# A graph-attention stack with layer 1 moved into the masks' memory, and the next graph's layer 0 set beside it

### What is the reference?

```python
def _L0_gnn_ref(x, adj, W1, a1, W2, a2):        # 8 heads of 32, then one head of 128
    h = jnp.einsum('bnf,hfd->bhnd', x, W1)
    f1 = jnp.einsum('bhnd,hd->bhn', h, a1[:, :D]); f2 = jnp.einsum('bhnd,hd->bhn', h, a1[:, D:])
    e = jax.nn.leaky_relu(f1[..., :, None] + f2[..., None, :], ALPHA)
    att = jax.nn.softmax(jnp.where(mask[:, None, :, :], e, NEG), axis=-1)
    hp = jax.nn.elu(jnp.einsum('bhij,bhjd->bhid', att, h))
    xc = hp.transpose(0, 2, 1, 3).reshape(B, N, H * Dh)
    h2 = jnp.einsum('bnk,kc->bnc', xc, W2)      # the kernel's layer 1, from here on
    ...                                         # the same attention with one head, elu
    return jax.nn.elu(hp2) + x
# _L1_gnn_ref, _L2_gnn_ref: one head of 128 (the kernel's layers 2 and 3)
def _L3_gnn_ref(...):                           # the kernel's layer 4, over all graphs
    w = _masked_row_softmax(adjT)
    region = _batch_norm(jnp.matmul(jnp.matmul(w, features), kernel_1) + bias_1, gamma_1, beta_1)
    people = jnp.matmul(jnp.transpose(w, (0, 2, 1)), region)
    return _batch_norm(jnp.matmul(people, kernel_2) + bias_2, gamma_2, beta_2)
h = jnp.maximum(_layernorm(x, axis=-1), 0.0)
x = x + _L0_gnn_ref(h, adj, ...)                # and so on with the other three
```

### What was edited?

Layer 1's tiles, values and results all lie in the masks' memory (64 bytes larger), with three tiles in the ring in place of four, and its third accumulator is a bank of its own. Layer 1 has its own small buffers (sums, mean, factors), so that layer 0 of the next graph no longer shares them. The transposes of the adjacency go through the three `late` banks in turn, and `tps` is gone. The first broadcast of a graph's rows now waits for layer 1's epilogue of the graph before. Four small buffers of the tail move into `late.Un`. The order of the steps is new on TensorE, ScalarE and VectorE.

```diff
 pe (from L tp 3 on)
-L tp 3, A head 2 1, L proj 3, A head 3 0, L bc 3, A head 3 1, A head 4 0,
-A head 4 1, L wt 3 0, L wt 3 1, L wt 3 2, L wt 3 3, A head 5 0, A head 5 1, A head 6 0, A head 6 1,
-L tp 4, L gproj, A head 7 0, A head 7 1, L gagg 0, L gagg 1, A tp 1 0, L gagg 2, L gagg 3, L gagg 4,
-L gagg 5, L gagg 6, L gagg 7, A tp 1 1, A proj 1, L gstat, A bc 1, L gq, A rows 1, L gout, A mean 1,
-C tr 0, A wt 1 0, C tr 1, A wt 1 1, C tr 2, A wt 1 2, C tr 3, A wt 1 3, C tr 4, C tp 0, C proj 0,
-C rows 0, C tr 5, C tr 6, C tr 7, C mean 0
+L tp 3, A head 2 1, L proj 3, L bc 3, A head 3 0, L wt 3 0, L wt 3 1, L wt 3 2,
+A head 3 1, L wt 3 3, A head 4 0, A head 4 1, A head 5 0, A head 5 1, L tp 4, L gproj, A head 6 0,
+A head 6 1, L gagg 0, L gagg 1, L gagg 2, L gagg 3, L gagg 4, L gagg 5, A head 7 0, L gagg 6, L gagg 7,
+A head 7 1, L gstat, A tp 1 0, L gq, L gout, A tp 1 1, C tr 0, A proj 1, A bc 1, C tr 1, A rows 1,
+A mean 1, C tr 2, C tr 3, A wt 1 0, A wt 1 1, A wt 1 2, C tp 0, A wt 1 3, C tr 4, C proj 0, C rows 0,
+C tr 5, C tr 6, C tr 7, C mean 0
 dve (its end)
-C ln 0 0, C ln 0 1, A rows 1, C lin 0, A rng 1, A arg 1, L gcut1 1,
-A val 1, L gcut2 1, A wt 1 0, A wt 1 1, A wt 1 2, A wt 1 3, L gend, A post2 1 0, A post2 1 1, C rows 0,
-C rng 0, A post3 1 0, C arg 0, A post3 1 1, C val 0 0, C cut1 0, C degrees
+C ln 0 0, C ln 0 1, A rows 1, A rng 1,
+A arg 1, L gend, A val 1, C lin 0, A wt 1 0, A wt 1 1, A wt 1 2, A wt 1 3, C rows 0, A post2 1 0,
+A post2 1 1, C rng 0, A post3 1 0, C arg 0, A post3 1 1, C val 0 0, C cut1 0, C degrees
...
-        early.ring = early.M[:, :, :, :].rearrange("p g t n -> p (g t n)").bitcast(F32).rearrange("p (r n) -> p r n", n=N)
-        early.V1 = early.vf[:, VS:VS + L1W].rearrange("p (t c) -> p t c", t=NT)
...
+        words = masks[:, :].bitcast(F32)
+        early.tiles = [words[:, n:n + N] for n in (0, N, 2 * N + NT)]
+        early.V1 = words[:, 3 * N + NT:3 * N + NT + L1W].rearrange("p (t c) -> p t c", t=NT)
+        early.U1 = words[:, 0:L1W].rearrange("p (t c) -> p t c", t=NT)
+        early.O1 = early.U1[:, :, 0:F]
+        early.ex1 = words[:, L1W:L1W + N].rearrange("p (t c) -> p t c", t=NT)
...
+        tbanks = [late.gen[:, b, :].bitcast(BF16) for b in range(3)]
...
             def bcast(g, h):
-                    wait(early, g, "f2_range", 1)
+                    if g.off >= 1:
+                        wait(early, g.next(-1), "post", 1)
...
             def wt(g, layer, p):                    # VectorE
-                    if j >= RING:
-                        wait(st, g, "tile_done", DONE[layer] + j - RING + 1)
+                    ring = len(st.tiles)
+                    if j >= ring:
+                        wait(st, g, "tile_done", DONE[layer] + j - ring + 1)
...
             def tr(g, u):                           # TensorE
                 wait(prep, g, "adj_conv", NT)
-                if u:
-                    wait(prep, g, "at_ready", u)
-                elif g.off >= 1:
-                    wait(prep, g.next(-1), "at_ready", NT)
+                if u >= 3:
+                    wait(prep, g, "at_ready", u - 2)
+                else:
+                    if u == 0 and g.off >= 1:
+                        wait(prep, g.next(-1), "at_ready", NT)
+                    if g.off >= 2:
+                        wait(late, g.next(-2), "gen_free", USE[4]["q"] + 1 + u)
...
             def mask(g, i):
                 if i == 0:
                     wait(early, g, "v_ready", 1)
+                    if g.off >= 1:
+                        wait(early, g.next(-1), "act_slot", EARLY["act_slot"])
...
             def wt(g, layer, p):                    # TensorE
-                    banks = [st.mps[:, 0, :], st.mps[:, 1, :], st.gen[:, use % st.banks, :]]
+                    banks = [st.mps[:, 0, :], st.mps[:, 1, :], third[:, :]]
```

More of the change, by code:

```diff
@@ L25 @@
 LOADS = 16
-EARLY = dict(ln_var=1, ln_log=1, rstd=1, nmr=1, h_ready=2, res_h=1, gen_full=25, gen_free=25, mean_lhs=2, f2_range=2,
+EARLY = dict(ln_var=1, ln_log=1, rstd=1, nmr=1, h_ready=2, res_h=1, gen_full=24, gen_free=24, mean_lhs=2, f2_range=2,
              f2_gmax=2, args=2, exps=3, v_ready=4, even_land=64, odd_land=64, rowland=16, act_cmp=8, mplus=16,
-             slot_full=26, act_slot=26, weights=8, tile_done=7, mneg=4, eexp=4, xc_ready=2)
+             slot_full=27, act_slot=27, post=1, weights=8, tile_done=7, mneg=4, eexp=4, xc_ready=2)
 LATE = dict(ln_var=3, ln_log=3, rstd=3, nmr=3, h_ready=6, gen_full=37, gen_free=37, mean_lhs=1, f2_range=2, f2_gmax=2,
@@ L75 @@
-L gout, C tr 0, C a8 0, C tr 1, C a8 1, C tr 2, C a8 2, C a8 3, C a8 4, C tr 3, C a8 5, A out1 1, C a8 6,
-C tp 0, A post3 1 0, C proj 0, C a8 7, A post3 1 1, C tr 4, C rows 0, C arg 0, C tr 5, C tr 6, C tr 7,
+C conv 0, A sel 0, L ln 2 0, C ln 0 0, L ln 2 1, A mask 0, L lin 2, A mask 1, L tp 2, L proj 2, A mask 2,
+A mask 3, L rows 2, L arg 2, C conv 1, L mean 2, A sel 1, A mask 4, L out1 2, A mask 5, L post3 2 0,
+A mask 6, L post3 2 1, A mask 7, C conv 2, A head 0 0, L ln 3 0, C conv 3, L ln 3 1, A head 0 1, A sel 2,
@@ new lines @@
+A head 1 0, L lin 3, A head 1 1, A sel 3, L tp 3, L proj 3, A head 2 0, A head 2 1, L arg 3, A sel 4,
+C conv 4, A head 3 0, A head 3 1, A sel 5, L out1 3, A head 4 0, A sel 6, L post3 3 0, L post3 3 1,
+L ln 4 0, L ln 4 1, A head 4 1, L lin 4, L tp 4, A head 5 0, L gproj, L gcut1 0, A head 5 1, L gcut2 0,
+A sel 7, L gagg 0, L gagg 1, A head 6 0, L gagg 2, A head 6 1, L gagg 3, C conv 5, L gagg 4, L gagg 5,
+L gagg 6, C conv 6, L gagg 7, C conv 7, L gcut1 1, A comb3 0, L gcut2 1, A head 7 0, A head 7 1, L gstat,
@@ L77 @@
+A tp 1 0, L gq, A comb3 1, A tp 1 1, L gout, C ln 0 1, A proj 1, A rows 1, C tr 0, A arg 1, C a8 0,
+C tr 1, C a8 1, C tr 2, C lin 0, A mean 1, C a8 2, C a8 3, C a8 4, C tp 0, C tr 3, A out1 1, C proj 0,
+A post3 1 0, C a8 5, C rows 0, A post3 1 1, C a8 6, C arg 0, C a8 7, C tr 4, C tr 5, C tr 6, C tr 7,
 C mean 0
@@ L79 @@
     dve="""
[L80 to L85, removed]
-A val 1, L gcut2 1, A wt 1 0, A wt 1 1, A wt 1 2, A wt 1 3, L gend, A post2 1 0, A post2 1 1, C rows 0,
-C rng 0, A post3 1 0, C arg 0, A post3 1 1, C val 0 0, C cut1 0, C degrees
+A cut2 0, L ln 2 0, L ln 2 1, L lin 2, A sel 0, A val 0 1, L rows 2, A cut1 1, L rng 2, L arg 2, L val 2,
+L wt 2 0, L wt 2 1, A cut2 1, L wt 2 2, L wt 2 3, A sel 1, L post2 2 0, L post2 2 1, L post3 2 0,
+L post3 2 1, L ln 3 0, L ln 3 1, L lin 3, A sel 2, A sel 3, L rng 3, L arg 3, L val 3, L wt 3 0,
+L wt 3 1, L wt 3 2, A sel 4, L wt 3 3, A sel 5, L post2 3 0, L post2 3 1, L post3 3 0, L post3 3 1,
+L ln 4 0, L ln 4 1, L lin 4, A sel 6, L gcut1 0, L gcut2 0, A sel 7, A comb1 0, A comb2 0, L greg,
+L gcut1 1, A comb3 0, L gcut2 1, A comb1 1, A comb2 1, A comb3 1, C ln 0 0, C ln 0 1, A rows 1, A rng 1,
+A arg 1, L gend, A val 1, C lin 0, A wt 1 0, A wt 1 1, A wt 1 2, A wt 1 3, C rows 0, A post2 1 0,
+A post2 1 1, C rng 0, A post3 1 0, C arg 0, A post3 1 1, C val 0 0, C cut1 0, C degrees
 """,
@@ L187, in stream @@
             st.meanb = sb(name + "_meanb", [P, HD if heads > 1 else F], F32)
-            st.mean_lhs = sb(name + "_mlhs", [P, 2 if heads > 1 else 1, P], F32)
+            st.mean_lhs = sb(name + "_mlhs", [P, 1, P], F32)
             st.csum = sb(name + "_csum", [P, 4], F32)
@@ L207, in stream @@
             st.banks = gen_banks
+            if heads > 1:
+                st.mlhs1 = sb(name + "_mlhs1", [P, 2, P], F32)
+                st.meanb1 = sb(name + "_meanb1", [P, F], F32)
+                st.csum1 = sb(name + "_csum1", [P, 4], F32)
+                st.f2r1, st.f2g1 = sb(name + "_f2r1", [P, 2], F32), sb(name + "_f2g1", [P, 2], F32)
+                st.Cb1 = sb(name + "_cb1", [P, 1], F32)
+                st.args1, st.fac1 = sb(name + "_args1", [P, 1, NT], F32), sb(name + "_fac1", [P, 2, NT], F32)
+            else:
+                st.mlhs1, st.meanb1, st.csum1, st.f2r1, st.f2g1 = st.mean_lhs, st.meanb, st.csum, st.f2r, st.f2g
+                st.Cb1, st.args1, st.fac1 = st.Cb, st.args, st.fac
             return st
@@ L213, in adjacency_gnn_stack @@
         prep.per, prep.S = PREP, {k: sem("prep_" + k) for k in PREP}
-        tps = pb("tps", [P, N], BF16)
+        third = pb("early_third", [P, 512], F32)
         VF, VS = NT * H * 2 * E, NT * (H + 1) * 2 * E
@@ L220, in adjacency_gnn_stack @@
         early.Fb = sb("early_fb", [P, 2, N], F32)
-        early.M = sb("early_m", [P, 2, NT, N], FP8)
+        masks = sb("early_m", [P, 2 * NT * N + 64], FP8)
+        early.M = masks[:, 0:2 * NT * N].rearrange("p (g t n) -> p g t n", g=2, t=NT)
         early.rows = sb("early_rows", [P, 2, N], F32)
@@ L267, in adjacency_gnn_stack @@
         L1W = NT * E1
-        early.ring = early.M[:, :, :, :].rearrange("p g t n -> p (g t n)").bitcast(F32).rearrange("p (r n) -> p r n", n=N)
-        early.V1 = early.vf[:, VS:VS + L1W].rearrange("p (t c) -> p t c", t=NT)
[L270 to L274, removed]
+        words = masks[:, :].bitcast(F32)
```

(85 more changed lines are left out.)

17 lines of the change are left out of this document (6 added, 11 removed).

### What does the profiler show before the change?

The page is one execution under the profiler, slowest core; times in us unless marked ns, Lnnn a source line. Parts: engine busy times, 40 slices in busy tenths (PEclk is TensorE's granted clock), DMA queues, the critical chain, the costliest instruction groups (busy, mean ns, idle before and its releaser), DMA issues.

```text
span 1804.2 us, 51612 instructions
## 1 busy us (share of the span) xinstructions
PE 1525.3 (85%) x21588; PEld 1306.5 (72%) x21588; DVE 1328.7 (74%) x2532; ACT 907.7 (50%) x1804; POOL 18.2 (1%) x43
## 2 busy tenths in 40 slices
PE   1696799897999699897999699897989799865587
PEld 0486589875987589875997589876987599855553
DVE  2558788958897688948897689958896789845424
ACT  4443745556454645556454645555554634512214
POOL 0000000000000000000000000000000000000000
PEclk9797999998999899998999899998999899987788
DMA  4221111201220111202220111102210001004003
GB/s 132 71 85 48 47 60 50 61 13 71 73 72 2 61 60 50 61 13 71 73 72 2 61 60 50 61 13 71 85 60 13 25 25 50 2 34 130 1 4 93
DMA packets 55118, 94.19 MB, mean 52 GB/s; under 512 B 5664, under 2 KB 35616, under 8 KB 54880
## 3 DMA queue, kind: packets, MB, share of 16 engines
q1 hardware_dynamic: 54880, 90.80, 15.7%
HBM read 79.37 MB, written 11.27 MB: 50 GB/s over the span
## 4 chain that ended last, share of the span: by engine, by line
PE 64%; DVE 20%; issue 7%; ACT 4%; DMA 1%; DVEq 0%; POOL 0%; SPq 0%; ACTq 0%; POOLq 0%
PE early_mps L1213 14%; PE late_gen L1248 13%; PE early_mps L1196 12%; PE early_mps L1248 5%; PE late_gen L1306 4%; PE early_gen L1161 3%; PE early_gen L1225 2%; PE late_gen L1284 2%; PE late_gen L1161 2%; DVE early_m L918 2%; PE late_gen L1225 2%; DVE early_hn L946 1%; PE early_gen L1248 1%; DVE xres L1011 1%; DVE early_vf L907 1%
## 5 line engine op out<-in xcount | busy, mean ns | idle before, releaser
L1213 PE MATMUL early_mps<-early_vf,early_m 128*128 128x66 bf16 x12288 | 401.3, 194 | 26.9 <-ACT early_vf L630 19.8
L1213 PEld LDWEIGHTS early_mps<-early_vf,early_m 128*128 128x128 fp8e4 x12288 | 397.3, 97 | 34.4 <-issue 33.4
L1196 PE MATMUL early_mps<-early_vf,ADJ 128*128 128x264 bf16 x1536 | 215.0, 302 | 50.5 <-DVE early_vf L907 45.9
L1248 PE MATMUL late_gen<-late_hn,late_ring 128*128 128x129 f32 x2048 | 233.6, 276 | 4.9 <-DVE late_ring L937 4.9
L918 DVE TENSOR_SCALAR early_m<-early_fb,early_nf 128x1024 fp8e4<-128x1024 f32 x320 | 217.7, 748 | 27.2 <-issue 13.2
L1248 PEld LDWEIGHTS late_gen<-late_hn,late_ring 128*128 128x128 f32 x2048 | 231.6, 193 | 6.0 <-issue 5.8
L1196 PEld LDWEIGHTS early_mps<-early_vf,ADJ 128*128 128x128 fp8e4 x1536 | 155.7, 102 | 108.8 <-issue 59.1
L616 ACT ACTIVATE early_m<-early_fb,early_bigf 128x1024 uint8<-128x1024 f32 x192 | 206.2, 1140 | 24.4 <-PE early_mps L1213 15.1
L925 DVE TENSOR_TENSOR early_m<-early_m,ADJ 128x1024 uint32<-128x1024 uint32 x128 | 151.1, 1221 | 15.2 <-ACT early_m L616 9.3
L937 DVE SCALAR_TENSOR_TENSOR late_ring<-late_ht,late_fac,ADJ 128x1024 f32<-128x1024 f32 x128 | 156.7, 1279 | 2.8 <-PE late_gen L1248 2.2
L937 DVE SCALAR_TENSOR_TENSOR early_m<-early_fb,early_fac,ADJ 128x1024 f32<-128x1024 f32 x64 | 79.9, 1282 | 91.8 <-PE early_gen L1248 77.6
(11 more groups left out here) (236 smaller groups left out, 2094.9 us busy)
## 6 DMA issues: line engine op xcount, KB each, us to landing
adj_in<-in_adj SPq DMA_DIRECT2D x64, 512.0 KB, 4.8
early_fb<-rows_dram SPq DMA_DIRECT2D x64, 512.0 KB, 4.2
xres<-in_x SPq DMA_DIRECT2D x8, 512.0 KB, 4.2
gt_dram<-late_hn SPq DMA_DIRECT2D x7, 512.0 KB, 2.7
early_vf<-gt_dram SPq DMA_DIRECT2D x14, 256.0 KB, 5.4
x_dram<-xres SPq DMA_DIRECT2D x6, 512.0 KB, 5.6
ADJ<-x_dram SPq DMA_DIRECT2D x6, 512.0 KB, 7.9
out<-ADJ SPq DMA_DIRECT2D x12, 256.0 KB, 2.9
```

Source lines behind the costliest of these rows:

```text
L1196: last = nc.tensor.matmul(early.mps[:, i % 2, 0:H * E], AT[:, g.par, j, i * P:(i + 1) * P], V0[q][:, j, :, E:2 * E], start=(j == 0 and q = ...
L1213: last = nc.tensor.matmul(early.mps[:, k % 2, i * 2 * E:(i + 1) * 2 * E], early.M[:, h % 2, j, (HT * f + i) * P:(HT * f + i + 1) * P], V0[ ...
L1248: last = nc.tensor.matmul(banks[b][:, c:c + E1], tile[:, i * P:(i + 1) * P], st.V1[:, j, :], start=(j == 0 and i == tiles[0]), stop=(j == ...
```

### How long did it take before?

| | |
|---|---|
| median of 3 runs | 1800.76 us (1800.27 to 1805.32) |
| profiled execution | 1806.49 us, span 1804.2 us |
| TensorE (PE) busy | 1525.3 us, 85% |
| VectorE (DVE) busy | 1328.7 us, 74% |
| ScalarE (ACT) busy | 907.7 us, 50% |
| chain that ended last | PE 64%, DVE 20%, issue 7%, ACT 4% |
| mean granted clock of TensorE | 0.925 |
| DMA queue q1 | 15.7% of 16 engines' span |

### What did the forecast say?

The prediction took TensorE to bound the steady state. From 1800.8 us it took 16 for shorter chains and 4 for the filling, and added 4 for late tiles: 1784.8, forecast as 1784 us, between 1758 and 1808.

### Did it help?

The kernel now needs 0.92% less time.

The changed kernel takes 1785.36 us, the median of 4 runs (1784.68 to 1789.12), against 1802.68 us for the kernel before on the same chip (1800.27 to 1805.32): a ratio of 0.9908, with a 95% interval of 0.9886 to 0.9930, so 17 us less.

What follows compares the result with a forecast made beforehand.

Steps and rivals of the forecast that it cites:

- a sum of 1800.8 - 16 - 4 + 4: Time before, less 16 us for shorter chains and 4 us in the filling, plus 4 us for late layer 1 tiles.
- the step at 2 us in each of eight graphs: Between layer 1's end and the next masks: layer 0's projection follows about 2 us sooner, 16 us in eight graphs.
- The reason given for it: At layer 1's end: transposes before its last two tiles and column sums before its epilogue let the projection start 2 us sooner.
- three banks in turn for the adjacency's transposes save 4 us in the filling: Pipeline filling: rotating banks remove exposed transpose waits, 4 us once, estimated from 4.3 us of waits about one steady graph.
- layer 1's tiles would be late by under 1 us a graph, 4 us in all: Layer 1's start: tiles lose their cover on TensorE, giving a bubble under 1 us, 4 us in all.
- The strongest way to the other side: Layers 1 and 3 start tiles with little cover; VectorE 4 us late per graph, giving 1813; slower overall had chance 0.19.
- only idle time can be won: On TensorE: the change moves no arithmetic off it, so only its idle time, some 20 us in 204, can shrink.
- shorter gaps help the clock: On TensorE: a little shorter gaps should help the clock; no size was given.
- the global layer's last product, moved ahead, to hide the combination of the heads: On TensorE: this product, formerly part of 10.5 us covering layer 1's tiles, now stands ahead and hides the heads' combination.

### Why was the prediction right?

I forecast 1784 us, with a sum of 1800.8 - 16 - 4 + 4, and 1785.36 was measured. The change was forecast at 16 us and was 17, but several steps did not hold as they were put, and others were left out and cancel, so that the sum meets the time within 1 us is partly luck.

**The main cause is the shorter chain from layer 1's last product to the next graph's first mask product.** It fell from 22 to 20 us, and from 25 to 23 us where it passes the end of the loop body. The seven chains together fell from 160.4 to 144.8 us, 15.7 us. I had priced the step at 2 us in each of eight graphs; there are seven such chains, at 2.2 us. With layer 0's transposes and column sums put back behind layer 1, and nothing else undone, the kernel took 1802.36 us, the time of before. With the end of layer 1 as changed, on the new memory and banks, and the old order in all else, it took 1788.39 us, against 1805.89 for the old order throughout. The chain is VectorE's in the main: VectorE was busy for 19.56 of 22.12 us of one before, and for 18.12 of 19.84 after. Part of what the hoist is worth in time goes with the granted clock: with it undone, its three runs at a mean clock of 0.918 to 0.919 took 7 to 13 us more than the changed kernel's one at 0.918, and the other seven ran at a lower clock. Whether the lower clock follows from the longer chain is not shown.

**The reason given for it was not the whole step.** I named the transposes ahead of the last two tiles and the sums ahead of the epilogue. The projection did start 2.4 us sooner, but that alone would not have been enough: with only the sums put back, each chain grew by 1.4 us, as VectorE's epilogue and sums then end after the projection; with the transposes back too it grew by 2.0. The transposes back alone were not tried. And there is a third part, on ScalarE, that I didn't name: its copies of the projection stand ahead of the epilogue's exponential. Where transposes and sums were hoisted under the old order without this, the projection stood 2.85 us for a bank, the chains grew to 172.9 us, and the kernel took 1820.28 us.

**That three banks in turn for the adjacency's transposes save 4 us in the filling held in the trace, not as a saving by itself.** The first masks came 4.4 us sooner, though I had taken the 4 us from a steady stretch, so that they agree is luck. But with the new memory and banks under the old order the time was 1805.89 us, no better than before: the 48.1 us of waits between transposes turned into 48.3 us more at the masks. What the banks do is make the new order possible: with the transposes one by one in the changed kernel it took 1852.79 us, 67 us more.

**That layer 1's tiles would be late by under 1 us a graph, 4 us in all, was right.** TensorE waited 4.1 us for them over the eight graphs, and 0.9 before. The strongest way to the other side, 4 us late in each graph for layers 1 and 3, did not come: layer 3's tiles were late by 5.5 us in the whole run, and by 4.9 before.

**That only idle time can be won, and that shorter gaps help the clock, was wrong.** TensorE's busy time fell by 11.8 us, from 1525.3 to 1513.5, which is over half of the span's 21.3, and its idle time by 9.5. In the seven chains its busy time fell by 15.2 us, in part as work was moved out of them; in the six stretches from the first masks to layer 1's end it grew by 10.9, and their idle time fell by 7.7. The mean granted clock went from 0.925 to 0.920. The longest gap, ahead of the masks, did not shrink: it grew from 45.9 to 58.3 us over the run, as work of that stretch was moved ahead of it. The stretch from the first masks to layer 1's end, which TensorE fills, became 0.5 us longer in each of the six graphs (3.2 us), which I had not in the sum. Neither had I 2.0 us won in the first graph and 2.4 us in the drain, which more than cover it.

**A wait was left out of the sum.** I expected the global layer's last product, moved ahead, to hide the combination of the heads. It did: TensorE's wait for it, 1.0 us in two steady graphs before, is not among the waits after. But in the new order the global layer's statistics stand ahead of layer 1's projection on TensorE, right behind the heads, and VectorE has not finished the squares that they sum: TensorE waits there for 18.0 us over the run, against 4.1 before. In return its waits inside the head product for ScalarE's copies fell from 19.8 to 8.5 us.

### What carries over to other kernels?

Find the chain that crosses the border from one item to the next, and count what each engine does in it; here a wait inside it that was taken away alone came back at its end. When a step is hoisted into the item before, hoist its share on every engine, the copy that frees its bank above all, or an engine that takes its steps in order will hold it up behind a step that waits. A change of buffers may be worth nothing under the old order and yet be what the new one rests on, so test it in both.

### What did the hardware show that was not expected?

TensorE's matmuls of one shape take up to twice as long in one part of a graph as in another, and the granted clock tells where. In the changed kernel it waits in each steady graph for 2.0 us at the statistics of the global layer, for VectorE's last step ahead of them, and the clock falls right behind. The windows of the changed kernel (busy time and instructions of each engine, the granted clock, DMA share, GB/s):
```profile
541.00:544.00 3.00, 3.00 (x97) 2.88 (x93) 2.93 (x6) 1.46 (x5) 0.00 (x0) 1.00 0.63 180
544.00:547.00 3.00, 1.02 (x11) 1.03 (x10) 3.00 (x4) 2.00 (x2) 0.00 (x0) 1.00 0.01 3
547.00:550.00 3.00, 3.00 (x24) 3.00 (x23) 3.00 (x4) 1.62 (x3) 0.00 (x0) 0.78 0.03 5
550.00:554.00 4.00, 4.00 (x76) 3.93 (x77) 3.93 (x4) 1.55 (x5) 0.00 (x0) 0.50 0.00 0
554.00:560.00 6.00, 6.00 (x18) 2.15 (x16) 5.00 (x13) 0.99 (x2) 0.00 (x0) 0.59 0.00 0
```
A granted clock of 1.00 is 2.4 GHz and 0.50 is 1.2 GHz. The Trainium skill, page "TensorE: Matmul & The Clock Gate", section "What's actually happening", says that the gate follows how busy the engine has recently been; the trace agrees, as the fall comes behind 3 us with 1.02 us of work. The global layer's last product, which now stands there, went from 387 to 436 ns a matmul and cost 15.7 us more busy time in the run (86.9 to 102.6); the transposes ahead of layer 1's projection went from 18.0 to 24.8 us. The broadcast of layer 1's rows, which in before stood in the slow stretch of most graphs (6.01 us for eight matmuls in one graph, 3.68 in the next), went from 40.6 to 28.8 us. So part of this cost only changed its place.

The same fall can come at another point in other runs. The statistics' first 16 matmuls, with the same wait ahead of them, in the changed kernel and then in the one with the sums put back:
```profile
545.98 1.94 PE L1318 MATMUL late_gen<-ones,late_on 128*128 128x1 f32 x16 [1.98 <-DVE late_hn L1058]
```
```profile
549.48 3.57 PE L1318 MATMUL late_gen<-ones,late_on 128*128 128x1 f32 x16 [1.97 <-DVE late_hn L1058]
```
They took 1.94 us at full clock (1.00 from 544.0 to 547.0) and 3.57 us mostly at half clock (0.50 from 550.3 to 553.3). Five of the six rests of the second kernel were 179.5 to 180.7 us long, against 178.2 to 179.0 in the changed kernel. Whether the sums' place caused that or only the point at which the run fell in was not tried.
